# Keep-counting of a four-layer graph network: comparisons by chunks of 512, shared between VectorE and ScalarE

### Which function is being tuned?

```python
# layer 0 (attention, 8 heads of 32)
h = (x @ W_w.T + W_b).reshape(N, 8, 32)
e = leaky_relu(s_src[:, None, :] + s_dst[None, :, :], 0.2)
attn = softmax(where(adj[:, :, None] == 0, -1e9, e), axis=1)
h_prime = einsum('ijh,jhd->ihd', attn, h).reshape(N, 256)
# layer 2 (at most 64 neighbours are kept)
Ab = A > 0
keep = Ab & (cumsum(Ab, axis=1) <= 64)
cnt = keep.sum(axis=1, keepdims=True)
nb_mean = keep @ X / maximum(cnt, 1)
# layers 1 and 3 use adj in other products; layer 3 takes 5 gated steps
```

### What does the change do?

The comparison goes by single banks of 512 targets. VectorE takes banks 0 and 1 with the same comparison; ScalarE takes banks 2 and 3 as a sigmoid of 64 x (limit - count), which gives 1 or 0 for whole counts. TensorE goes through the banks in the order 0, 2, 1, 3, with one signal and one wait for each. The copies of the degrees are shared in the same way and stand directly behind the counts, no longer among the masks of head 0. All of ScalarE's masks of head 0 now stand behind its last count, and the tables and weights stand between the counts on both engines. A constant of 128x1 is set for the sigmoid's bias. The diff, without that constant's set-up:

```diff
@@ -203,7 +205,8 @@
                                                       sem("srow_out"), sem("srow_st"))
         cmax_l, cmax, tabs_d, tabs_e, tabs = (sem("cmax_l"), sem("cmax"), sem("tabs_d"), sem("tabs_e"), sem("tabs"))
         g_first, g_done, ft_hi, ft_lo = sem("g_first"), sem("g_done"), sem("ft_hi"), sem("ft_lo")
-        cum_mm, kept = sem("cum_mm"), sem("kept")
+        cum_mm, kept = sem("cum_mm"), [sem("kept_v"), sem("kept_a")]
         degb_mm, degb_cp, deg_mm, deg_cp, deg_rd = (sem("degb_mm"), sem("degb_cp"), sem("deg_mm"),
                                                     sem("deg_cp"), sem("deg_rd"))
         sbc_in = [sem("sbc_in0"), sem("sbc_in1")]
...
@@ -579,20 +583,18 @@
                 rows_tensor(PS[:, 6 + t % 2, 0:DC], HT0, W0, t, DC, (ones[:, :], brow)).then_inc(feat, 1)
 
             def count_tensor(t):
-                for pair in range(2):
+                for c in (0, 2, 1, 3):
                     if t >= 1:
-                        pe.wait_ge(kept, 2 * (t - 1) + pair + 1)
-                        for c in (2 * pair, 2 * pair + 1):
-                            mm = t_.matmul(PS[:, c, :], after[:, :], AT[:, t - 1, c * CH:(c + 1) * CH], start=False,
-                                           stop=(t == T), skip_group_check=True)
+                        pe.wait_ge(kept[c // 2], 2 * (t - 1) + c % 2 + 1)
+                        mm = t_.matmul(PS[:, c, :], after[:, :], AT[:, t - 1, c * CH:(c + 1) * CH], start=False,
+                                       stop=(t == T), skip_group_check=True)
                     if t == T:
                         mm.then_inc(degb_mm, 1)
                         continue
                     pe.wait_ge(at_in[t], 16)
-                    for c in (2 * pair, 2 * pair + 1):
-                        mm = t_.matmul(PS[:, c, :], upto[:, :], AT[:, t, c * CH:(c + 1) * CH], start=(t == 0),
-                                       stop=False, skip_group_check=True)
-                    mm.then_inc(cum_mm, 1)
+                    t_.matmul(PS[:, c, :], upto[:, :], AT[:, t, c * CH:(c + 1) * CH], start=(t == 0),
+                              stop=False, skip_group_check=True).then_inc(cum_mm, 1)
 
             pe.wait_ge(consts, 5)
             for q in range(T // 2):
...
@@ -608,7 +610,7 @@
                 .then_inc(srow_mm, 1)
             for t in range(1, T + 1):
                 count_tensor(t)
-            pe.wait_ge(degb_cp, 2)
+            pe.wait_ge(degb_cp, 4)
             for t in range(T):
                 mm = t_.matmul(PS[:, 7, t:t + 1], degb[:, t * P:(t + 1) * P], share[:, 0:1], start=True, stop=True)
             mm.then_inc(deg_mm, 1)
...
@@ -836,6 +838,18 @@
                 a_.activation(HF[:, :, t, 0:DH], PS[:, 6 + t % 2, 0:D].rearrange("p (h c) -> p h c", h=H),
                               ACT.Copy, scale=1.0 / PR).then_inc(feat_out, 1)
                 a_.activation(sv[:, :, t], PS[:, 6 + t % 2, D:DC], ACT.Copy, scale=1.0 / PR).then_inc(feat_out, 1)
+            def keep_scalar(t):
+                for c in (2, 3):
+                    act.wait_ge(cum_mm, 4 * t + 2 * (c - 1))
+                    a_.activation(KT[:, t, c * CH:(c + 1) * CH], PS[:, c, :], ACT.Sigmoid, scale=-STEEP,
+                                  bias=cap_c[:, :], saturate=False).then_inc(kept[1], 1)
+            def degree_scalar():
+                for c in (2, 3):
+                    act.wait_ge(degb_mm, 2 * (c - 1))
+                    a_.activation(degb[:, c * CH:(c + 1) * CH], PS[:, c, :], ACT.Copy).then_inc(degb_cp, 1)
 
             for i in range(LN_STEPS):
                 norm_scalar(0, HN0, HT0, i)
...
@@ -856,6 +870,8 @@
                 feature_out(t)
             act.wait_ge(srow_mm, 1)
             a_.activation(SROW, PS[:, 6, 0:P], ACT.Copy).then_inc(srow_out, 1)
+            for t in range(5):
+                keep_scalar(t)
 
             act.wait_ge(tabs_d, 1)
             a_.activation(E1, SCR, ACT.Exp, bias=up_c[:, :]).then_inc(tabs_e, 1)
...
@@ -875,8 +891,15 @@
                 act.wait_ge(neg_ready, n)
                 a_.activation(TN[:, lo:hi], TN[:, lo:hi], ACT.Exp).then_inc(exp_ready, 1)
 
+            for t in range(5, 8):
+                keep_scalar(t)
             weights_high(0)
+            for t in range(8, 12):
+                keep_scalar(t)
             weights_high(1)
+            for t in range(12, T):
+                keep_scalar(t)
+            degree_scalar()
             for h in range(H):
                 act.wait_ge(sbc_in[h % 2], 16 * (h // 2 + 1))
                 for k, t in enumerate(ON_ACT):
...
@@ -887,11 +910,6 @@
                         act.wait_ge(tabs, 1)
                     a_.activation(MS[:, n % NM, :], SBC[h % 2], ACT.Relu, scale=BIG, bias=BIGS[:, h, t:t + 1],
                                   saturate=False).then_inc(y_act, 1)
-                    if h == 0 and k == 5:
-                        for pair in range(2):
-                            act.wait_ge(degb_mm, pair + 1)
-                            a_.activation(degb[:, pair * HALF:(pair + 1) * HALF].rearrange("p (b n) -> p b n", b=2),
-                                          PS[:, 2 * pair:2 * pair + 2, :], ACT.Copy).then_inc(degb_cp, 1)
                     if k == 3 and h == 0:
                         weights_high(2)
                     if k == 7 and h + 3 < H:
...
@@ -1066,11 +1084,11 @@
                 split_low(brow[32:33, D:DC], PS[0:1, 7, 4 * H:6 * H], PR, brow[0:1, D:DC]).then_inc(brow_lo, 1)
 
             def keep(t):
-                for pair in range(2):
-                    sync(cum_mm, 2 * t + pair + 1)
-                    v.tensor_scalar(KT[:, t, pair * HALF:(pair + 1) * HALF].rearrange("p (b n) -> p b n", b=2),
-                                    PS[:, 2 * pair:2 * pair + 2, :], CAP + OWN - 0.5, None, ALU.is_le, saturate=False)\
-                        .then_inc(kept, 1)
+                for c in range(2):
+                    sync(cum_mm, 4 * t + 2 * c + 1)
+                    v.tensor_scalar(KT[:, t, c * CH:(c + 1) * CH], PS[:, c, :], CAP + OWN - 0.5, None, ALU.is_le,
+                                    saturate=False).then_inc(kept[0], 1)
 
             for i in range(LN_STEPS):
                 norm_vector(0, HN0, HT0, i, lambda e, t: e.wait_ge(x_in_s[t // TH], 16))
...
@@ -1083,26 +1101,28 @@
                 if i == W0_AT + 3:
                     fold_low_0()
 
-            for t in range(5):
-                keep(t)
+            keep(0)
             sync(feat_out, 2 * T)
             s_src, s_dst = sv[:, 0:H, :], sv[:, H:2 * H, :]
             v.reduce_max(cm[:, 0, :], s_dst, axis=AX.X).then_inc(cmax_l, 1)
             v.tensor_scalar(BIGS, s_dst, BIG, None, ALU.mult).then_inc(tabs, 1)
             v.tensor_scalar(NEGS, s_dst, -1.0, None, ALU.mult).then_inc(tabs, 1)
-            keep(5)
+            for t in range(1, 5):
+                keep(t)
             sync(cmax, 1)
             top = cm[:, 1, :].unsqueeze(2).to_broadcast([P, H, T])
             v.tensor_tensor(SCR, s_dst, top, ALU.subtract).then_inc(tabs_d, 1)
             v.tensor_tensor(SCM, s_src, top, ALU.add).then_inc(tabs, 1)
             sync(tabs, 3)
             v.tensor_scalar(RAT, SCM, 0.8, RATIO_MAX, ALU.mult, ALU.min).then_inc(tabs, 1)
-            keep(6)
+            for t in range(5, 7):
+                keep(t)
             sync(tabs_e, 2)
             for e, tab in ((0, E1), (1, E2)):
                 v.tensor_tensor(GR[:, 0, :, e, :], HF[:, 0], tab[:, 0].unsqueeze(2).to_broadcast([P, T, E]),
                                 ALU.mult).then_inc(g_first, 1)
-            keep(7)
+            for t in range(7, 9):
+                keep(t)
 
             def weights_low(h):
                 sync(ft_hi, h + 1)
...
@@ -1111,11 +1131,14 @@
                                 FT[:, h, :, 0].rearrange("p t e c -> p t (e c)"), ALU.subtract).then_inc(ft_lo, 1)
 
             weights_low(0)
-            for t in range(8, 11):
+            for t in range(9, 12):
                 keep(t)
             weights_low(1)
-            for t in range(11, T):
+            for t in range(12, T):
                 keep(t)
+            for c in range(2):
+                sync(degb_mm, 2 * c + 1)
+                v.tensor_copy(degb[:, c * CH:(c + 1) * CH], PS[:, c, :]).then_inc(degb_cp, 1)
 
             def head_sums(h, part):
                 lo, hi = ((0, 3), (3, 5), (5, 6))[part]
```

More of the change, by code:

```diff
@@ L44, in gnn_stack_kernel @@
     BIG = float(2.0 ** 60)
+    STEEP = 64.0
     EPS = 1e-5
@@ L161, in gnn_stack_kernel @@
         up_c = sb("up_c", [P, 1], F32)
+        cap_c = sb("cap_c", [P, 1], F32)
         a_sel = sb("a_sel", [P, K, 2 * H], F32)
@@ L372, in _ @@
             g.memset(up_c[:, :], UP).then_inc(pool_c, 1)
+            g.memset(cap_c[:, :], STEEP * (CAP + OWN - 0.5)).then_inc(pool_c, 1)
             g.memset(brow[:, :], 0.0).then_inc(brow_zero, 1)
-            pool.wait_ge(pool_c, 7)
+            pool.wait_ge(pool_c, 8)
```

(6 more changed lines are left out.)

### What does the profiler show before the change?

One profiled execution on the slowest core, in us unless ns is written; L12 is line 12 of the kernel. 1 busy time (PEld: TensorE's weight loads), 2 busy tenths in 40 slices (PEclk: granted clock), 3 DMA queues, 4 the chain that ended last, 5 costly groups with the idle time before them and its releaser, 6 DMA issues.

```text
span 1086.9 us, 17456 instructions
## 1 busy us (share of the span) xinstructions
PE 1033.7 (95%) x7349; PEld 603.5 (56%) x7349; DVE 642.8 (59%) x1138; ACT 472.1 (43%) x643; POOL 30.9 (3%) x52
## 2 busy tenths in 40 slices
PE   3879999999899999999999999999999999999987
PEld 2528989999754754754444444444444444444435
DVE  5597999999951551541486137711683158513784
ACT  5558699999551351451342023301341133212333
POOL 4021100000000000000000000000000000000000
PEclk9999999999999999999999999999999999999999
DMA  8910112211140030052012000210021001200002
GB/s 152 119 62 2 41 40 79 97 62 61 49 74 6 6 73 1 9 135 91 1 25 49 5 1 20 34 25 1 1 40 40 1 1 29 50 1 1 1 1 78
DMA packets 80777, 42.38 MB, mean 39 GB/s; under 512 B 63925, under 2 KB 77626, under 8 KB 79674
## 3 DMA queue, kind: packets, MB, share of 16 engines
q1 hardware_dynamic: 77626, 37.06, 13.5%
q0 software_dynamic: 2304, 4.20, 3.9%
q10 hardware_dynamic: 768, 0.00, 0.0%
HBM read 34.88 MB, written 4.26 MB: 36 GB/s over the span
## 4 chain that ended last, share of the span: by engine, by line
PE 77%; DVE 9%; issue 2%; ACT 1%; DVEq 0%
PE ps L497 36%; PE ps L732 14%; PE ps L728 14%; PE ps L545 5%; PE ps L653 4%; DVE arena L1201 3%; DVE arena L1188 2%; PE ps L629 1%; DVE arena L1131 1%; PE ps L678 1%; PE ps L549 1%; ACT arena L1042 0%; PE ps L685 0%; DVE arena L1137 0%; DVE arena L1172 0%
## 5 line engine op out<-in xcount | busy, mean ns | idle before, releaser
L497 PE MATMUL ps<-arena 128*128 128x512 fp8e4 x1792 | 388.6, 379 | 0.0
L497 PEld LDWEIGHTS ps<-arena 128*128 128x128 f16 x1792 | 175.3, 98 | 210.8
L536 DVE SCALAR_TENSOR_TENSOR arena<-ps,arena 128x512 f16<-128x512 f32 x56 | 38.5, 691 | 267.3 <-ACT arena L530 267.1
L888 ACT ACTIVATE arena<-arena 128x2048 fp8e4<-128x2048 f32 x96 | 183.6, 1991 | 3.2 <-PE ps L653 3.2
L728 PE MATMUL ps<-arena 128*128 128x512 f16 x720 | 175.0, 379 | 0.0
L732 PE MATMUL ps<-arena 128*128 128x512 f16 x720 | 175.0, 379 | 0.0
L530 ACT ACTIVATE arena<-ps 128x512 f16<-128x512 f32 x56 | 33.2, 596 | 272.8 <-PE ps L497 272.8
L653 PE MATMUL ps<-arena 128*128 128x132 f16 x2048 | 127.3, 223 | 6.5 <-DVE arena L1131 6.3
L653 PEld LDWEIGHTS ps<-arena 128*128 128x128 fp8e4 x2048 | 121.7, 99 | 8.3 <-DVE arena L1131 5.9
L1367 DVE SCALAR_TENSOR_TENSOR ps<-degb,vcol,ps 128x512 f32<-128x512 f16 x120 | 89.0, 752 | 60.5 <-PE ps L732 60.3
L728 PEld LDWEIGHTS ps<-arena 128*128 128x128 f16 x720 | 70.4, 98 | 85.0 <-issue 0.2
(11 more groups left out here) (137 smaller groups left out, 749.6 us busy)
## 6 DMA issues: line engine op xcount, KB each, us to landing
arena<-source_scores SPq DMA_DIRECT2D x8, 1024.0 KB, 4.8
arena<-in_adj_t POOLq DMA_DIRECT2D x16, 256.0 KB, 20.1
arena<-in_x SPq DMA_DIRECT2D x2, 1024.0 KB, 7.5
residual<-arena SPq DMA_DIRECT2D x1, 2048.0 KB, 7.7
arena<-residual SPq DMA_DIRECT2D x1, 2048.0 KB, 8.5
out<-arena SPq DMA_DIRECT2D x8, 256.0 KB, 2.2
arena<-arena SPq DMA_TRANSPOSE x112, 2.5
arena<-in_l_r_t SPq DMA_DIRECT2D x3, 256.0 KB, 6.5
```

Source lines behind the costliest of these rows:

```text
L497: mm = nc.tensor.matmul(PS[:, n, :], HN[:, t, s, k * P:(k + 1) * P], adj[:, t, c * CH:(c + 1) * CH], start=(t == 0 and s == 0), stop=(t == ...
L536: nc.vector.scalar_tensor_tensor(QT[:, 1, k, c * CH:(c + 1) * CH], PS[:, n, :], 1.0 / ST, QT[:, 0, k, c * CH:(c + 1) * CH], ALU.mult, ALU. ...
L888: a_.activation(MS[:, n % NM, :], SBC[h % 2], ACT.Relu, scale=BIG, bias=BIGS[:, h, t:t + 1], saturate=False).then_inc(y_act, 1)
```

### What were the times without the change?

| Before | |
|---|---|
| median of three runs | 1086.49 us |
| profiled execution | 1088.64 us, span 1086.9 us |
| busy PE, DVE, ACT, POOL | 1033.7, 642.8, 472.1, 30.9 us |
| matmuls of 128x512 fp8 at L497 | 1792, 388.6 us busy |
| comparisons (L1071) | 32, from 39.9 us to 84.9 us |
| second matmul block of the counts (tile 1 on) | starts at 44.69 us |
| exponentials of the tables (L861, L862, L864) | 0.40, 0.38, 0.29 us |
| products of head 0 on DVE (L1103) | 2, together 1.32 us |
| weights of a head, high on ACT (L871), low on DVE (L1109) | 1.08 us, 1.25 us |
| last mask of the last head ends on ACT | 277.0 us |

### Faster or slower?

The edit hardly moved the run time (+0.32%).

The changed kernel takes 1090.53 us (median of 8 runs, 1089.20 to 1092.02) beside 1087.05 us before (8 runs, 1086.08 to 1089.37). The ratio is 1.0032, with a 95% interval of 1.0022 to 1.0043: slower by 3.5 us. The profiled execution took 1091.71 us, with a span of 1090.0 us against 1086.9.

What follows compares the result with a forecast made beforehand. TensorE was to bound the counts and head 0: 44.7 + 26 + 9 + 2 frees ScalarE at about 82 us, plus 8.6 gives 90.6 against 89.78, about +1 us to the end: 1087.5 us, range 1082.5 to 1091.

Steps and rivals of the forecast that it cites:

- Step 1: Among the counts, VectorE's 32 comparisons (37.7 us) set the pace; halved, they cost VectorE about 21 us.
- Step 2: Among the counts, TensorE becomes the limit: 1.74 us a tile against 2.36, 26 us for fifteen tiles.
- Step 3: Among the counts, table switches at 1.28 us each, exponentials, and heads 0 and 1's products and weights stall some 9 us.
- Step 4: At head 0's start, four masks of 1.94 us and an AND, 8.6 us, precede the first base product: 90.6 against 89.78 us.
- Step 5: From head 0 on, the shift of about +1 us passes to the end; TensorE bounds head 0, ScalarE hardly idles later.
- The other side: Among the counts, switches and small products hide in waits: stalls 4 us, base products 4 to 5 us earlier, 1082.5 us.

### Why was the prediction right, and which term was too small?

**The outcome.** The forecast was 1087.5 us, about 1 us over the time before, within 1082.5 to 1091; the kernel took 1090.53, 3.5 us more than before. The direction and the mechanism held. The largest chance had been given to a change within 0.2%, and the loss is 0.32%: it came out larger than the sum had it, and only 0.5 us inside the range.

**The main cause, shown.** The shared counts do finish sooner, at 82.2 us in place of 84.9, but the change pays for it twice. First, ScalarE no longer makes masks of head 0 while VectorE counts: the first mask starts at 83.19 us and not at 68.06, where six masks had been made before the counts ended. So the ANDs, VectorE's read of the degrees, which stands behind the fifth AND, and the first base product, which needs that read, wait for it. With this alone put into the kernel before, its counts untouched, the time rose by 7.8 us, to 1094.87. Second, the sigmoid's table has to be switched with that of Exp, and TensorE stands meanwhile: with a Relu in its place, which needs no switch of its own (and gives other values in half of the keep mask), the changed kernel took 1085.39 us, 5.1 us less, and less than the kernel before (ratio 0.9985, 0.9976 to 0.9994).

**Step 1: VectorE sets the pace of the counts, the split halves its work.** Right. On VectorE 32 half comparisons took 21.7 us where 21 were forecast, and on ScalarE the sigmoids took 0.69 us each, the upper end of the forecast.

**Step 2: TensorE becomes the limit at 1.74 us a tile of eight matmuls.** Right between stops: its matmuls start 0.216 us apart, and both readers, VectorE and ScalarE, wait for it (14.0 and 9.0 us).

**Step 3: stalls of 9 us, from three table switches, the exponentials, and the products and weights of heads 0 and 1.** This is the term that was too small, and its parts were off in both directions. From the start of tile 1 at 44.69 us to the last four matmuls at 81.33 lie 36.6 us; with 26.1 for fifteen tiles, 10.5 are stalls. The stops themselves, counted as time from one matmul's start to the next beyond 0.216 us, make some 7.6 us of them, less than the 9 forecast: 2.1 at the first switch, 2.9 at the other two with the exponentials, and about 2.6 for products and weights where 4 were forecast. The sum had no term for the other 3 us: behind the stops of 1.94 and 2.76 us the granted clock averaged 0.67 and 0.66 over five us, and 15 matmuls started 0.39 to 0.43 us apart, the pace of the lower of the two levels (1.2 in place of 2.4 GHz). So a part that was too large hid one that was missing. With other matmuls filling these two stops the clock stayed at 1.00 and the time fell by 1.6 us. ScalarE was free at 83.19 us, not at 82.

**Step 4: four masks and an AND, 8.6 us, then the first base product.** Right: 83.19 to 91.81 us, 8.6 us. With the degrees read before the first AND of head 0 the product no longer waits, and the time fell to 1086.39 us. Of these 4.1 us, 2.9 are seen in the trace as the edit's own work: 2.0 of wait and the rest in matmuls that run faster without it. The same edit on the kernel with the Relu moved the next matmuls by 2.9 us, too.

**Step 5: this shift passes to the end, because TensorE bounds head 0 and ScalarE has next to no idle time in the later heads.** The shift does pass, and a little more was added. Of the two reasons the first held: from the matmuls behind the first base product to the sums of head 0 both kernels take 24.24 us. The second held only from head 4 on: in heads 1 to 3 of the kernel before ScalarE had waited 7.5 us for VectorE before its exponentials (5.47, 1.32 and 0.74), and 3.4 us in the changed one. ScalarE's own delay, 15.1 us at its first mask, was down to 2.5 us by the exponentials of head 1 (130.44 for 127.95); it was TensorE's delay that stayed. The product itself took 3.31 us in place of 2.86 at a lower clock (0.56 from 90 to 95 us), which makes the shift of 2.0 into 2.5 at the next matmuls. At the sums of heads 1 and 2 it is 2.5 and 1.9, from those of head 3 on 3.1, and so it stays to the end of the span. The 0.6 us from 2.5 to 3.1 are clock too: one block of 55 matmuls takes 4.97 us in place of 3.34 in each trace, in head 1 before the change, where it costs 0.6 us, and in head 2 after it, where it costs 1.2. Whether the change or the single execution decides where that block falls isn't shown; a trace of the changed kernel with its stops filled has none.

**The other side.** The way to a gain that was named, with the switches hidden in other waits and the time at 1082.5 us, didn't happen, since hardly a wait was left to hide them in: up to 55.89 us ScalarE had waited 0.18 us between one half comparison and the next. One switch did hide: the fourth, back to Exp at 127.87 us in head 1, was followed by 1.29 us of waiting for VectorE. That the forecast overlooked it cost nothing here; with the degrees read early Exp followed that load at once, on an engine that was then the limit. What is left without the two costs is also measured: Relu and early read together give 1082.50 us, 4.3 us under the kernel before in the same runs (1086.76).

**The price of a switch.** The Trainium skill, "ScalarE: Activation LUTs", section "What ACT_TABLE_LOAD costs", gives 1283 ns for the load and about 1380 ns for a drain with it, 2.66 us a switch. The load agrees to the nanosecond with these traces; the drain doesn't show: the load starts at 55.89 us where the sigmoid before it ends at 55.88, and Exp starts at 57.19, 0.02 us after the load. The measurement decides: 1.3 us of ScalarE's time a switch, here. The section "Table sets: the hidden batching unit" of the same page of the Trainium skill says that cheap functions such as Relu are in every set; the run with the Relu agrees, with one load in place of three among the counts.

### What carries over to other kernels?

Before work is moved to an engine that seems idle, look at what it makes in advance, and follow the first consumer of the next stage: here 15 us of head start on ScalarE, six masks made in advance, were worth more than the 2.7 us that the counts gained. A small wait put in a convenient place (the read of the degrees behind the fifth AND) costs nothing as long as its engine is fed, and becomes the critical one when the feed moves; a change of schedule has to carry such waits with it. A function that selects 0 or 1 should be taken from the table that is loaded, or the switches be counted together with what stands still during them.

### What did the runs show of the hardware?

- TensorE's clock fell after stops of 2 to 3 us: granted 0.67 and 0.66 over five us, with matmuls of 128x512 at 0.43 us from start to start, not 0.216. It isn't a fixed price: an execution of the same counts was granted 1.00 in the first of these stretches, and behind a third stop, of 1.92 us at 76.14 us, the clock stayed at 1.00 (75 to 80 us). The Trainium skill, "TensorE: Matmul & The Clock Gate", section "What's actually happening", says of the start of a kernel that the number of slow matmuls differs from run to run. These traces show the same in the middle of one: among the same counts 15 matmuls started 0.39 to 0.43 us apart in one execution and 8 in another (the kernel with the degrees read early, which has the same counts).
- The stop ahead of the first base product made what follows it dearer too. From the start of that product to the start of the second one, 64 matmuls, the four kernels with the wait of 2.0 us took 4.99 to 5.38 us, and the three without it (the kernel before, and the two with the early read) 4.32 to 4.53 us.
- Halving the comparison from 1024 to 512 columns took it from 1.218 to 0.689 us, and two halves on VectorE with no wait between them took 1.29 us together (39.89 us), so that the split in itself costs little.
